# A two-layer graph network on one core: VectorE takes over squares and masked counts, ACT reads more single edges

## Chip, cores and metric

One Trainium2 chip, one core. The metric is the device time of one execution in microseconds (us), and the median of three runs is given. The profile is of one further execution.

## The reference, cut to what matters

100,000 nodes with 48 features, 25,000 edges sorted by their target node.

```python
h = max(layernorm(x), 0)
x = x + relu(segment_sum(edge_weight[:, None] * (h @ w)[src], dst, N) + b)      # layer 1
h = max(layernorm(x), 0)
tmp = concatenate([h[dst], h[src], edge_attr_32], axis=1)                       # 48 + 48 + 32
msg = max(tmp @ W1 + b1, 0) @ W2 + b2
x = x + segment_sum(msg, dst, N)                                                # layer 2
```

`layernorm` subtracts the mean over the 48 features and divides by the root of the variance plus 1e-5.

## The kernel before, in words

The edges are padded to 49 groups (NG) of 4 tiles (GT) of 128 edges, 196 tiles. One partition holds one edge of a tile. There are three stages.

**Layer 1** (`one`). For each group POOL gathers the source rows of x, one indirect DMA for each tile (line 299), 12 groups ahead (AHEAD1). DVE centres the rows: sum (414), difference `xc` (415). ACT squares them (516), DVE sums the squares to `var` (420), ACT takes the root (520), DVE makes the reciprocal (442) and the weighted rows `wh` (446). PE spreads the target ids over the partitions (626); DVE compares them with the ids of the column (410) into `same`, which marks equal targets, and PE multiplies `wh` by it (633), so that each edge holds the sum of all earlier and own edges of its target within the group. ACT copies the sums (526), PE multiplies them by w (641), ACT copies counts and totals (532, 533). An edge that is the first of its target in the group is the lead; the others add into spare rows. To find it, DVE counts, masked by `earlier`, the equal edges in the same tile (433), and ACT counts those in earlier tiles of the group with three copies that accumulate (566). POOL then adds the group's totals to `agg` in DRAM, four indirect DMAs (331). The adds of a group wait until those of the group before have landed (`layer.added`).

**Source sums** (`src2`), the middle stage. POOL gathers the rows of `agg` at the source ids (307) into `summed_src`, a ring of 8 groups (RING): before its first gather of group g it waits until `src2.centred` has passed g - 7, that is until group g - 8 is centred. DVE adds them to the rows of x (468), centres, and normalises. Between the groups the same engines make all nodes of the middle table: 28 chunks of 672 KB, spread over the first 38 groups (`chunks(g)`, PACE). For a chunk SyncE loads a piece of `agg` and of x, ACT copies max(agg, 0) to three PSUM banks (580), DVE adds x in three pieces (456), SyncE stores it to `mid` and, 18 chunks later, copies it to the output.

**Layer 2** (`two`) gathers the target rows of `mid` (315), 7 groups ahead, centres and normalises them, transposes all 128 features, multiplies by W1 and W2, sums over `same` as before, and adds to the output (331).

**Rows read singly.** Each gather is an instruction of POOL (rows of lines 299, 307, 315). Some tiles are not gathered but read edge by edge, 128 small DMAs of 192 bytes (line 230): the last tile of some groups by SyncE (BY_SP1, BY_SP2), the last but one of others by ACT (BY_ACT1, BY_ACT2), which issues 16 rows in each turn from turn 3 on, 10 of them before its copy of the sums and 6 behind it in layer 1, 7 and 9 in layer 2. `begins_of` loads the row offsets into registers first. `by_pool` says which tiles POOL gathers, `landed` counts what a group waits for.

The order on each engine is the order of the program; nothing is planned at run time. In the middle stage ACT's order in turn g is square(g), the relu copies of g's chunk, root(g - 1); DVE's is group g up to `xc`, the chunk's additions, variance(g - 1), normal(g - 2).

Of the kernel before, what the change touches and what calls it, by code (L numbers as in the profile page):

```python
# [4 lines left out]
N, D, E = 100000, 48, 25000  # L5
DE, HID = 32, 128
P = 128
GT = 4
# [23 lines left out]
BY_ACT1, FROM1, TURN1 = (13, 21, 29, 37, 45), 3, 16  # L32

BY_ACT2, FROM2, TURN2 = (13, 21, 29, 37, 45), 3, 16
# [6 lines left out]
def gnn_kernel(nc, x, ids, dst_rows, ew, ea, w, b, w1, b1, w2, b2, out):  # L41
# [14 lines left out]
    with ExitStack() as ctx:  # L56
# [14 lines left out]
        earlier = sb("earlier", [P, P])  # L71
# [30 lines left out]
        xc = sb("xc", [P, 4, GT, D])  # L102
        sq = sb("sq", [P, 4, GT, D])
        total = sb("total", [P, GT])
        var = sb("var", [P, 4, GT])
        std = sb("std", [P, 4, GT])
        rstd = sb("rstd", [P, 2, GT])
        scale = sb("scale", [P, GT])
        scratch = sb("scratch", [P, GT, P], bf16)
        scalar_scratch = sb("scalar_scratch", [P, sum(range(GT)) * P], bf16)  # L110
        n_tile = sb("n_tile", [P, GT])
        n_tiles = sb("n_tiles", [P, 2, GT])
# [41 lines left out]
        class Layer:  # L154

            def __init__(self, n):
# [3 lines left out]
                self.squared = sem(f"squared{n}")  # L160
# [12 lines left out]
        read_by_sp1, read_by_sp2 = sems("read_by_sp1_", len(BY_SP1)), sems("read_by_sp2_", len(BY_SP2))  # L173
        read_by_act1, read_by_act2 = sems("read_by_act1_", len(BY_ACT1)), sems("read_by_act2_", len(BY_ACT2))
# [28 lines left out]
        def by_pool(layer, t):  # L203
            g, k = divmod(t, GT)
            if layer is one:
                return not (k == GT - 1 and g in BY_SP1 or k == GT - 2 and g in BY_ACT1)
            return not (layer is two and (k == GT - 1 and g in BY_SP2 or k == GT - 2 and g in BY_ACT2))
# [86 lines left out]
        def _(pool):  # L294
# [53 lines left out]
            for t in range(NT):  # L348
                gather_src(t)
# [12 lines left out]
        def _(dve):  # L362
# [14 lines left out]
            while n < P:  # L377
# [6 lines left out]
                   nc.vector.tensor_scalar(earlier[:, :], count_up[:, :], lane[:, 0:1], None, ALU.is_lt),  # L384
                   *[nc.vector.tensor_scalar(spare[:, t:t + 1], lane[:, :], float(NPAD + t * P), None, ALU.add) for t in range(GT)],
                   nc.vector.memset(ones[:, :], 1.0), nc.vector.memset(eps[:, :], EPS),
                   nc.vector.memset(n_tiles[:, :, 0:1], 0.0), nc.vector.memset(wh[:, :, :, D:D + 1], 1.0))
# [25 lines left out]
            def centre(layer, g, rows):  # L413
                passed(nc.vector.tensor_reduce(total[:, :], rows, AX.X, ALU.add))  # L414
                nc.vector.scalar_tensor_tensor(out=xc[:, g % 4, :, :], in0=over_features(total[:, :]), scalar=-1.0 / D,  # L415
                                               in1=rows, op0=ALU.mult, op1=ALU.add).then_inc(layer.centred, 1)

            def variance(layer, g):
                dve.wait_ge(layer.squared, g + 1)
                nc.vector.tensor_reduce(var[:, g % 4, :], sq[:, g % 4, :, :], AX.X, ALU.add).then_inc(layer.var_ready, 1)  # L420

            for g in range(NG):
# [14 lines left out]
                variance(one, g)  # L437
                dve.wait_ge(spread_used, g + 1)
                dve.wait_ge(one.std_ready, g + 1)
                passed(away,  # L440
                       nc.vector.tensor_tensor(n_before[:, :], n_tile[:, :], n_tiles[:, g % 2, :], ALU.add),
                       nc.vector.reciprocal(rstd[:, g % 2, :], std[:, g % 4, :]))
                passed(nc.vector.scalar_tensor_tensor(out=lead[:, :], in0=n_before[:, :], scalar=0.0, in1=offset[:, :],
                                                      op0=ALU.is_equal, op1=ALU.mult),
                       nc.vector.tensor_tensor(scale[:, :], rstd[:, g % 2, :], weight[:, tiles(g)], ALU.mult))
                nc.vector.scalar_tensor_tensor(out=wh[:, g % 2, :, 0:D], in0=xc[:, g % 4, :, :], scalar=0.0,  # L446
                                               in1=over_features(scale[:, :]), op0=ALU.max, op1=ALU.mult).then_inc(one.h_ready, 1)
# [11 lines left out]
            def normal(layer, g, rows):  # L459
                dve.wait_ge(layer.std_ready, g + 1)  # L460
                passed(nc.vector.reciprocal(rstd[:, g % 2, :], std[:, g % 4, :]))
                nc.vector.scalar_tensor_tensor(out=rows, in0=xc[:, g % 4, :, :], scalar=0.0, in1=over_features(rstd[:, g % 2, :]),  # L462
                                               op0=ALU.max, op1=ALU.mult).then_inc(layer.h_ready, 1)

            for g in range(NG + 2):
                if g < NG:
                    dve.wait_ge(src2.gathered[g % RING], landed(src2, g))
                    passed(nc.vector.scalar_tensor_tensor(out=from_src(g), in0=summed_src[:, g % RING, :, :], scalar=0.0,
                                                          in1=from_src(g), op0=ALU.max, op1=ALU.add))
                    centre(src2, g, from_src(g))  # L470
# [244 lines left out]
```

## Time and profile before

| | us |
|---|---|
| median of 3 runs | 1467.42 (1466.41 to 1467.68) |
| the profiled execution, its own time | 1470.26 |
| its span | 1467.6 |
| POOL busy | 1156.8 (79%) |
| PE busy | 834.5 (57%) |
| DVE busy | 576.0 (39%) |
| ACT busy | 320.7 (22%) |
| POOL's adds, layer 1 and layer 2 | 308.1 and 308.8, 196 each |
| POOL's gathers, three stages | 176.9 (181), 187.1 (196), 175.6 (180) |

How to read it: an engine's busy time leaves out what only its queue does, such as issuing DMAs and loading registers; "ACTq" and "SPq" rows show those. "Idle before" is the time an engine stood still ahead of an instruction, with what ended it; "issue" means that nothing in the profile was waited for. In the trace layer 1 runs from the start to about 611 us, the source sums' gathers from 611.1 to 857.7, layer 2's from 858.0 to the end.

### The profile page before, as it was taken

To read this page: it belongs to the slowest core of one execution; us is meant where nothing else is said; L and a number is where in the kernel's file an instruction comes from. 1 tells how busy PE (TensorE), PEld (TensorE's weight loads), DVE (VectorE), ACT (ScalarE), POOL (GpSimd) and SP (SyncE) were. 2 spreads that over 40 slices of the span, in tenths; PEclk is the share of its full clock that TensorE was granted. 3 is DMA by queue.
4 is the path that set the end of the run, shared out by engine and by line. 5 is a ranking of instruction groups with operands and counts; after the bars stand their busy time and mean duration, and the time that the engine had idled before them with its cause. 6 is when DMAs were issued, how large, how long until landed. Compare 5 with 4: busy or idle time off the path is not lost.

```text
span 1467.6 us, 17843 instructions
## 1 busy us (share of the span) xinstructions
PE 834.5 (57%) x2452; PEld 440.9 (30%) x2452; DVE 576.0 (39%) x2027; ACT 320.7 (22%) x968; POOL 1156.8 (79%) x953
## 2 busy tenths in 40 slices
PE   4666767654553453100000019999888878786894
PEld 1323333222221121000000015555454444453452
DVE  5454544433243343155656443333343323332331
ACT  2222222222121121033333112112222211111120
POOL 6788878888888888677777777888888888888885
PEclk9666556656565566555555557557888866767666
DMA  8622454222222222379989941222222222222222
GB/s 345 237 17 25 84 63 58 18 16 17 17 16 17 16 17 15 89 254 327 328 322 406 328 124 18 18 17 17 17 17 17 17 17 17 17 17 17 17 16 10
DMA packets 129111, 125.60 MB, mean 86 GB/s; under 512 B 101467, under 2 KB 111023, under 8 KB 128992
## 3 DMA queue, kind: packets, MB, share of 16 engines
q0 software_dynamic: 74272, 23.38, 19.4%
q1 hardware_dynamic: 25736, 94.72, 17.5%
q10 hardware_dynamic: 28984, 6.37, 2.2%
q14 instruction: 100, 0.82, 0.2%
q8 instruction: 19, 0.31, 0.1%
HBM read 76.02 MB, written 67.63 MB: 98 GB/s over the span
## 4 chain that ended last, share of the span: by engine, by line
POOL 58%; issue 18%; DMA 13%; PE 6%; ACT 2%; DVE 1%; ACTq 0%; POOLq 0%; DVEq 0%
POOL out_rows L331 17%; POOL agg L331 16%; POOL summed_src L307 12%; POOL cat L315 7%; DMA agg<-tot,row 6%; DMA out_rows<-tot,row 5%; POOL cat L299 5%; PE ps_sum L633 4%; PE ps_dst L626 1%; ACT scalar_scratch L566 1%; PE ps_out L641 1%; PE ps_hid L673 0%; DMA cat<-mid,idx 0%; DMA cat<-in_x,idx 0%; PE ps_hid L670 0%
## 5 line engine op out<-in xcount | busy, mean ns | idle before, releaser
L331 POOL DMA_INDIRECT agg<-tot,row x196 | 308.1, 1572 | 65.3 <-issue 58.0
L331 POOL DMA_INDIRECT out_rows<-tot,row x196 | 308.8, 1576 | 64.2 <-issue 58.9
L633 PE MATMUL ps_sum<-same,wh 128*49 128x512 f32 (+3 forms) x392 | 215.6, 726 | 249.3 <-DVE wh L446 249.3
L307 POOL DMA_INDIRECT summed_src<-agg,idx x196 | 187.1, 955 | 61.3 <-issue 59.1
L633 PE MATMUL ps_sum<-same,hid 128*128 128x512 f32 (+3 forms) x392 | 207.5, 700 | 43.3 <-ACT hid L614 43.3
L299 POOL DMA_INDIRECT cat<-in_x,idx x181 | 176.9, 977 | 58.5 <-issue 47.3
L315 POOL DMA_INDIRECT cat<-mid,idx x180 | 175.6, 976 | 54.9 <-issue 47.0
L666 PE MATMUL ps_catT<-ident,cat 128*128 128x128 f32 x196 | 38.1, 326 | 314.8 <-DVE cat L462 314.5
L410 DVE TENSOR_SCALAR same<-ps_dst,dst_col 128x128 f32<-128x128 f32 (+3 forms) x392 | 188.1, 541 | 0.1
L414 DVE TENSOR_REDUCE total<-cat 128x4 f32<-128x192 f32 x147 | 51.4, 350 | 347.4 <-DMA cat<-in_x,idx 178.0
L633 PEld LDWEIGHTS ps_sum<-same,wh 128*49 128x49 f32 x392 | 70.3, 194 | 383.9 <-DVE wh L446 244.7
L420 DVE TENSOR_REDUCE var<-sq 128x4 f32<-128x192 f32 x147 | 51.0, 347 | 296.7 <-ACT sq L516 296.7
L526 ACT ACTIVATE sumT<-ps_sum 49x512 f32<-49x512 f32 (+1 forms) x98 | 58.2, 594 | 485.1 <-PE ps_sum L633 476.8
L633 PEld LDWEIGHTS ps_sum<-same,hid 128*128 128x128 f32 x392 | 112.2, 301 | 139.7 <-issue 78.5
L626 PE MATMUL ps_dst<-dst_line,ident 49*128 49x512 f32 x196 | 135.5, 778 | 0.0
L641 PEld LDWEIGHTS ps_out<-w_sb,sumT 49*128 49x128 f32 (+1 forms) x784 | 111.5, 211 | 76.9 <-ACT sumT L526 60.0
L666 PEld LDWEIGHTS ps_catT<-ident,cat 128*128 128x128 f32 x196 | 25.4, 166 | 319.8 <-issue 277.1
L641 PE MATMUL ps_out<-w_sb,sumT 49*128 49x49 f32 (+1 forms) x784 | 113.9, 292 | 3.6 <-ACT sumT L526 3.6
L516 ACT ACTIVATE sq<-xc 128x192 f32<-128x192 f32 x147 | 53.0, 361 | 241.1 <-DVE xc L415 241.1
L673 PEld LDWEIGHTS ps_hid<-w_sb,catT 128*128 128x128 f32 x392 | 67.2, 259 | 49.8 <-ACT catT L611 28.8
L673 PE MATMUL ps_hid<-w_sb,catT 128*128 128x128 f32 x392 | 79.3, 365 | 0.0
L670 PE MATMUL ps_hid<-b_sb,ones 1*128 1x512 f32 x98 | 70.4, 805 | 0.0
(62 smaller groups left out, 671.4 us busy)
## 6 DMA issues: line engine op xcount, KB each, us to landing
cat<-mid SPq DMA_DIRECT2D x1408, 0.2 KB
cat<-in_x SPq DMA_DIRECT2D x1280, 0.2 KB
agg<-node_x SPq DMA_DIRECT2D x28, 672.0 KB
node_agg<-agg SPq DMA_DIRECT2D x28, 672.0 KB, 6.9
mid<-node_x SPq DMA_DIRECT2D x28, 672.0 KB, 4.5
out_rows<-mid SPq DMA_DIRECT2D x28, 672.0 KB, 12.6
node_x<-in_x SPq DMA_DIRECT2D x24, 672.0 KB, 8.8
cat<-in_x ACTq DMA_DIRECT2D x640, 0.2 KB
```

The lines of the kernel that those rows point to most:

```text
L299: pool.indirect_dma_start(cat[:, t, D:2 * D], None, x, bass.IndirectOffsetOnAxis(ap=idx[:, g, t % GT:t % GT + 1], axis=0))\
L307: pool.indirect_dma_start(summed_src[:, g % RING, t % GT, :], None, agg, bass.IndirectOffsetOnAxis(ap=idx[:, g, t % GT:t % GT + 1], axis=0))\
L315: pool.indirect_dma_start(cat[:, t, 0:D], None, mid, bass.IndirectOffsetOnAxis(ap=idx[:, g, c:c + 1], axis=0))\
L331: pool.indirect_dma_start(to, bass.IndirectOffsetOnAxis(ap=row[:, g * GT + t:g * GT + t + 1], axis=0), tot[:, slot, t * D:(t + 1) * D], No ...
L410: last = nc.vector.tensor_scalar(same_as(k, t), ps_dst[k % 2][:, 0:n], dst_col[:, g, t:t + 1], None, ALU.is_equal)
L526: nc.scalar.activation(sumT[0:height, g % 2, :], ps_sum[g % 2][0:height, :], ACT.Copy).then_inc(layer.sumT_ready, 1)
L626: nc.tensor.matmul(ps_dst[k % 2][:, :], ident[0:NG, g:g + 1].broadcast_to([NG, P]), dst_line[:, :], start=True, stop=True).then_inc(spread, 1)
L633: last = nc.tensor.matmul(ps_sum[g % 2][0:height, 0:n], left[:, t, :], same_as(k, t), start=t == GT - 1, stop=t == 0)
L641: last = nc.tensor.matmul(ps_out[g % 2][:, tile(t, width)], sumT[0:height, g % 2, tile(t)], right, start=True, stop=True)
L666: last = nc.tensor.transpose(ps_catT[:, tile(t)], cat[:, g * GT + t, :], ident[:, :])
L670: nc.tensor.matmul(ps_hid[:, :], ones[:, :], b1_sb[:, :, :].rearrange("a t n -> a (t n)"), start=True, stop=False)
L673: last = nc.tensor.matmul(ps_hid[:, tile(t)], catT[:, tile(t)], w1_sb[:, :], start=False, stop=t == GT - 1)
```

## The change

- DVE makes the squares, `xc` times `xc` over 48, right behind `xc`, and sums them at once; ACT keeps the root. Rings of `xc`, `var` and `std` shrink from four to two, `sq` to one.
- In layer 1 DVE's masked counts go over all columns up to a tile's own (128, 256, 384 and 512, with `earlier` widened by ones), and ACT's three accumulating copies go.
- In layers 1 and 2 DVE normalises first and compares afterwards. PE's sums therefore wait for the compare (`compared`, `spread_used`).
- In the middle stage DVE normalises group g - 1 in turn g, not g - 2, and ACT's order is root(g), eight single rows, then the relu copies.
- ACT reads 7 tiles in layer 1 (24 rows a turn, 14 before and 10 behind its copy of the sums), 2 tiles of `agg` in the middle stage (8 rows a turn, turns 0 to 31), 6 tiles in layer 2 (20 rows a turn: 7, 10, 3).
- In layer 1 `load_ahead` moves from behind the square to the end of the turn.

```diff
-BY_ACT1, FROM1, TURN1 = (13, 21, 29, 37, 45), 3, 16
-BY_ACT2, FROM2, TURN2 = (13, 21, 29, 37, 45), 3, 16
+BY_ACT1, FROM1, TURN1 = (12, 17, 23, 28, 33, 39, 44), 3, 24
+BY_ACT2, FROM2, TURN2 = (12, 19, 25, 31, 38, 44), 3, 20
+BY_ACTS, TURNS = (18, 34), 8
...
             for t in range(NT):
-                gather_src(t)
+                if by_pool(src2, t):
+                    gather_src(t)
...
             def centre(layer, g, rows):
                 passed(nc.vector.tensor_reduce(total[:, :], rows, AX.X, ALU.add))
-                nc.vector.scalar_tensor_tensor(out=xc[:, g % 4, :, :], in0=over_features(total[:, :]), scalar=-1.0 / D,
+                nc.vector.scalar_tensor_tensor(out=xc[:, g % 2, :, :], in0=over_features(total[:, :]), scalar=-1.0 / D,
                                                in1=rows, op0=ALU.mult, op1=ALU.add).then_inc(layer.centred, 1)
-            def variance(layer, g):
-                dve.wait_ge(layer.squared, g + 1)
-                nc.vector.tensor_reduce(var[:, g % 4, :], sq[:, g % 4, :, :], AX.X, ALU.add).then_inc(layer.var_ready, 1)
+                dve.wait_ge(layer.centred, g + 1)
+                passed(nc.vector.scalar_tensor_tensor(out=sq[:, :, :], in0=xc[:, g % 2, :, :], scalar=1.0 / D, in1=xc[:, g % 2, :, :],
+                                                      op0=ALU.mult, op1=ALU.mult))
+                nc.vector.tensor_reduce(var[:, g % 2, :], sq[:, :, :], AX.X, ALU.add).then_inc(layer.var_ready, 1)
+            def inverse(layer, g):
+                dve.wait_ge(layer.std_ready, g + 1)
+                passed(nc.vector.reciprocal(rstd[:, g % 2, :], std[:, g % 2, :]))
...
                 centre(one, g, from_src(g))
-                away = nc.vector.tensor_tensor(offset[:, :], dst_col[:, g, :], spare[:, :], ALU.subtract)
+                inverse(one, g)
+                passed(nc.vector.tensor_tensor(scale[:, :], rstd[:, g % 2, :], weight[:, tiles(g)], ALU.mult),
+                       nc.vector.tensor_tensor(offset[:, :], dst_col[:, g, :], spare[:, :], ALU.subtract))
                 wait(dve, one.summed, g - 1)
+                nc.vector.scalar_tensor_tensor(out=wh[:, g % 2, :, 0:D], in0=xc[:, g % 2, :, :], scalar=0.0,
+                                               in1=over_features(scale[:, :]), op0=ALU.max, op1=ALU.mult).then_inc(one.h_ready, 1)
                 compare(g, g).then_inc(compared, 1)
                 for t in range(GT):
+                    n = (t + 1) * P
+                    first = P * t * (t + 1) // 2
                     last = nc.vector.scalar_tensor_tensor(
-                        out=scratch[:, t, :], in0=ps_dst[g % 2][:, t * P:(t + 1) * P], scalar=dst_col[:, g, t:t + 1],
-                        in1=earlier[:, :], op0=ALU.is_equal, op1=ALU.mult, accum_out=n_tile[:, t:t + 1])
+                        out=scratch[:, first:first + n], in0=ps_dst[g % 2][:, 0:n], scalar=dst_col[:, g, t:t + 1],
+                        in1=earlier[:, GE - n:GE], op0=ALU.is_equal, op1=ALU.mult, accum_out=n_before[:, t:t + 1])
...
-            for g in range(NG + 2):
...
+            for g in range(NG):
+                dve.wait_ge(src2.gathered[g % RING], landed(src2, g))
...
+                if n < GT:
+                    dve.wait_ge(read_by_acts[BY_ACTS.index(g)], 16 * P)
...
+                centre(src2, g, from_src(g))
                 for c in chunks(g):
                     node_chunk(c)
-                if 0 <= g - 1 < NG:
-                    variance(src2, g - 1)
-                if 0 <= g - 2:
-                    normal(src2, g - 2, from_src(g - 2))
+                if g >= 1:
+                    normal(src2, g - 1, from_src(g - 1))
...
                 centre(two, g, from_dst(g))
+                normal(two, g, from_dst(g))
                 wait(dve, two.summed, g - 1)
                 compare(NG + g, g).then_inc(spread_used, 1)
-                variance(two, g)
-                normal(two, g, from_dst(g))
...
             for g in range(NG):
-                square(one, g)
-                load_ahead(g - AHEAD1)
-                act.wait_ge(compared, g + 1)
-                for t in range(1, GT):
-                    nc.scalar.activation(scalar_scratch[:, t * (t - 1) // 2 * P:t * (t + 1) // 2 * P], same_as(g, t)[:, 0:t * P],
-                                         ACT.Copy, accum_out=n_tiles[:, g % 2, t:t + 1])
                 root(one, g)
                 begins = x_begins(g)
-                x_rows(g, begins, 0, 10)
+                x_rows(begins[:14])
                 sums(one, g, D + 1)
-                x_rows(g, begins, 10, 6)
+                x_rows(begins[14:])
                 total1(g)
+                load_ahead(g - AHEAD1)
...
-            for g in range(NG + 1):
-                if g < NG:
-                    square(src2, g)
-                    for c in chunks(g):
-                        relu_chunk(c)
-                if g >= 1:
-                    root(src2, g - 1)
+            def sum_rows(g):
+                for tile, first, n in turn(g, 0, TURNS, len(BY_ACTS)):
+                    t = BY_ACTS[tile] * GT + GT - 1
+                    read_rows(act, src_tile(t), first, n, src_rows[:, tile, :], agg, read_by_acts[tile])
+            act.wait_ge(one.added, 16 * NT)
+            for g in range(NG):
+                root(src2, g)
+                sum_rows(g)
+                for c in chunks(g):
+                    relu_chunk(c)
...
             for g in range(NG):
-                square(two, g)
                 root(two, g)
...
-                mid_rows(g, begins, 0, 7)
+                mid_rows(begins[0:7])
...
-                mid_rows(g, begins, 7, 9)
+                mid_rows(begins[7:17])
                 sums(two, g, HID)
+                mid_rows(begins[17:])
...
             def node_sums(layer, k, g, left, height):
+                if layer is one:
+                    pe.wait_ge(compared, k + 1)
+                else:
+                    pe.wait_ge(spread_used, k + 1)
```

`turn(g, start, rows, n_tiles)` gives the pieces (tile, first row, count) of ACT's turn g.

## Rows read from the trace of the kernel before

**Rows 1.** The page: engine totals over the span, and shares of the last chain

```profile
PE 834.5 (57%) x2452; PEld 440.9 (30%) x2452; DVE 576.0 (39%) x2027; ACT 320.7 (22%) x968; POOL 1156.8 (79%) x953
...
POOL 58%; issue 18%; DMA 13%; PE 6%; ACT 2%; DVE 1%; ACTq 0%; POOLq 0%; DVEq 0%
```

**Rows 2.** Stretches: busy PE, PEld, DVE, ACT, POOL; PEclk, DMA share, GB/s

```profile
500.00:600.00 100.00, 44.94 (x126) 20.47 (x126) 34.30 (x154) 20.31 (x77) 79.86 (x60) 0.60 0.24 16
...
700.00:800.00 100.00, 0.00 (x0) 0.00 (x0) 58.39 (x159) 32.89 (x84) 75.85 (x80) 0.50 0.95 351
...
1200.00:1300.00 100.00, 80.22 (x247) 46.80 (x247) 32.03 (x88) 18.35 (x39) 81.07 (x63) 0.67 0.24 17
```

**Rows 3.** The page's groups: POOL's adds and gathers, busy, mean ns, idle before

```profile
L331 POOL DMA_INDIRECT agg<-tot,row x196 | 308.1, 1572 | 65.3 <-issue 58.0 <-DMA agg<-tot,row 6.7 <-ACT tot L533 0.6
...
L307 POOL DMA_INDIRECT summed_src<-agg,idx x196 | 187.1, 955 | 61.3 <-issue 59.1 <-DMA agg<-tot,row 1.8 <-DVE xc L415 0.3
...
L299 POOL DMA_INDIRECT cat<-in_x,idx x181 | 176.9, 977 | 58.5 <-issue 47.3
```

**Rows 4.** The chain that ended last, in order of time: landings of adds

```profile
195.60 4.65 DMA agg<-tot,row
...
443.57 3.14 DMA agg<-tot,row
```

**Rows 5.** Timeline of ACT and DVE in one turn of layer 1

```profile
91.61 1.86 ACTq L230 DMA_DIRECT2D cat<-in_x  x6
...
95.26 0.29 ACT L520 ACTIVATE std<-var,eps 128x4 f32<-128x4 f32 x1
...
95.92 3.39 ACTq L230 DMA_DIRECT2D cat<-in_x  x10
...
96.21 0.36 DVE L446 SCALAR_TENSOR_TENSOR wh<-xc,scale 128x192 f32<-128x192 f32 x1
...
97.28 1.92 DVE L410 TENSOR_SCALAR same<-ps_dst,dst_col 128x128 f32<-128x128 f32 x4
```

**Rows 6.** Timeline of PE and ACT at the first turn with rows

```profile
52.92 4.50 PE L633 MATMUL ps_sum<-same,wh 128*49 128x512 f32 x8 [3.16 <-DVE wh L446]
...
55.67 4.35 ACTq L230 DMA_DIRECT2D cat<-in_x  x10
...
60.12 0.59 ACT L526 ACTIVATE sumT<-ps_sum 49x512 f32<-49x512 f32 x1 [8.31 <-issue]
```

**Rows 7.** Lines 533 and 331: min/median/max ns, first and last start

```profile
L533 ACT ACTIVATE tot<-ps_out x49: 325/325/326, 28.6 to 596.0; 128x192 f32<-128x192 f32 x49
...
L331 POOL DMA_INDIRECT agg<-tot,row x196: 1542/1562/1754, 64.7 to 607.7; - x196
```

**Rows 8.** Timeline of POOL, DVE and ACT: group 25 of the source sums

```profile
737.14 1.02 POOL L307 DMA_INDIRECT summed_src<-agg,idx  x1 [0.30 <-issue]
...
747.65 0.36 DVE L468 SCALAR_TENSOR_TENSOR cat<-summed_src,cat 128x192 f32<-128x192 f32 x1 [1.69 <-DMA summed_src<-agg,idx]
...
748.43 0.42 DVE L415 SCALAR_TENSOR_TENSOR xc<-total,cat 128x192 f32<-128x192 f32 x1
...
749.15 0.53 ACT L580 ACTIVATE ps_sum<-node_agg 128x448 f32<-128x448 f32 x1
...
749.78 0.62 DVE L456 TENSOR_TENSOR node_x<-ps_sum,node_x 128x448 f32<-128x448 f32 x1 [0.93 <-ACT ps_sum L580]
...
751.38 0.34 DVE L420 TENSOR_REDUCE var<-sq 128x4 f32<-128x192 f32 x1
...
751.64 0.17 DVE L461 RECIPROCAL rstd<-std 128x4 f32<-128x4 f32 x1
...
752.30 0.36 DVE L468 SCALAR_TENSOR_TENSOR cat<-summed_src,cat 128x192 f32<-128x192 f32 x1
```

**Rows 9.** A stretch of 8 us while the output copies run

```profile
846.00:854.00 8.00, 0.00 (x0) 0.00 (x0) 2.25 (x8) 0.56 (x2) 6.12 (x7) 0.50 1.01 337
```

**Rows 10.** SyncE's queue in the same 8 us

```profile
845.98 8.09 SPq L230 DMA_DIRECT2D cat<-mid  x13
```

More of the change, by code:

```diff
@@ L204, in by_pool @@
             g, k = divmod(t, GT)
+            if layer is src2:
+                return not (k == GT - 1 and g in BY_ACTS)
             if layer is one:
@@ L459, in normal @@
             def normal(layer, g, rows):
[L460 to L462 removed]
+                inverse(layer, g)
+                nc.vector.scalar_tensor_tensor(out=rows, in0=xc[:, g % 2, :, :], scalar=0.0, in1=over_features(rstd[:, g % 2, :]),
                                                op0=ALU.max, op1=ALU.mult).then_inc(layer.h_ready, 1)
[L465 to L470 removed]
+            for g in range(NG):
+                dve.wait_ge(src2.gathered[g % RING], landed(src2, g))
+                n = sum(by_pool(src2, t) for t in range(g * GT, (g + 1) * GT))
+                x1 = [nc.vector.scalar_tensor_tensor(out=from_src(g)[:, 0:n, :], in0=summed_src[:, g % RING, 0:n, :], scalar=0.0,
+                                                     in1=from_src(g)[:, 0:n, :], op0=ALU.max, op1=ALU.add)]
+                if n < GT:
+                    dve.wait_ge(read_by_acts[BY_ACTS.index(g)], 16 * P)
+                    x1 += [nc.vector.scalar_tensor_tensor(out=from_src(g)[:, n, :], in0=src_rows[:, BY_ACTS.index(g), :],
+                                                          scalar=0.0, in1=from_src(g)[:, n, :], op0=ALU.max, op1=ALU.add)]
+                passed(*x1)
+                centre(src2, g, from_src(g))
                 for c in chunks(g):
                     node_chunk(c)
[L473 to L476 removed]
+                if g >= 1:
+                    normal(src2, g - 1, from_src(g - 1))
+            normal(src2, NG - 1, from_src(NG - 1))
             dve.wait_ge(consts_loaded, 16 * (3 + GT))
@@ L534, in total1, with turn, x_rows @@
                     .then_inc(one.tot_ready, 1)
-            def x_begins(g):
-                tile, done = divmod((g - FROM1) * TURN1, P)
-                if g < FROM1 or tile >= len(BY_ACT1):
-                    return []
-                return begins_of(act, src_tile(BY_ACT1[tile] * GT + GT - 2), done, TURN1, x)
-            def x_rows(g, begins, first, n):
-                tile, done = divmod((g - FROM1) * TURN1, P)
-                if begins:
+            def turn(g, start, rows, n_tiles):
+                row, end = max(0, g - start) * rows, min(n_tiles * P, (g - start + 1) * rows)
+                parts = []
+                while row < end:
+                    n = min(end - row, P - row % P)
+                    parts.append((row // P, row % P, n))
+                    row += n
+                return parts
+            def x_begins(g):
+                begins = []
+                for tile, first, n in turn(g, FROM1, TURN1, len(BY_ACT1)):
+                    line = src_tile(BY_ACT1[tile] * GT + GT - 2)
+                    begins += [(tile, first + k, begin) for k, begin in enumerate(begins_of(act, line, first, n, x))]
+                return begins
+            def x_rows(begins):
+                for tile, first, begin in begins:
                     t = BY_ACT1[tile] * GT + GT - 2
-                    read_from(act, begins[first:first + n], done + first, cat[:, t, D:2 * D], x, read_by_act1[tile])
+                    read_from(act, [begin], first, cat[:, t, D:2 * D], x, read_by_act1[tile])
             def load_ahead(n):
```

57 lines of the change are left out of this document (21 added, 36 removed).

## The prediction

> **What bounds the kernel now.** I read the engine totals of the page first, then the three stages one at a time. POOL is busy for 79% of the span, and in the chain that ended last POOL and its issue gaps hold 76% of the path [rows 1]. The stretches say it stage by stage: POOL is busy 80 to 81 us of every 100 in both layers and 76 in the source sums between them, while DVE and ACT reach 58 and 33 us at most [rows 2]. The missing fifth is no waiting: a gather has a mean of 0.955 to 0.977 us and an add 1.572 us, and behind each stands an issue gap of 0.30 us [rows 3]. So one gather taken from POOL is worth at most 0.977 + 0.30 = 1.28 us, or 0.955 + 0.30 = 1.255 us between the layers. The reader should also see the one thing that POOL can be held by and is not: the ring of eight source buffers. In the middle stage its gather of group g needs group g-8 centred by DVE.
>
> **What the change takes from POOL.** Fifteen tiles of 128 edges are read row by row by ACT where ten were: 7 for 5 in layer 1, 2 for none between, 6 for 5 in layer 2. That is five gathers: 2 x 1.28 + 2 x 1.255 + 1 x 1.28 = 6.35 us. Not all of it arrives. The adds of a group wait until those of the group before have landed. Landing takes 3.14 us in quiet stretches and 4.65 us near 195 us [rows 4]; a last add plus one gather cover 1.57 + 0.30 + 1.28 = 3.15 us. The new list leaves only one gather between groups 14 and 15, at about 230 us, which exposes up to 1.5 us; two gathers there, as now, expose 0.2 us. I put the loss at 0.6 us of the 2.56, bounds 0 and 1.5. Layer 1 gives 2.0 us, layer 2 gives 1.3 us. The middle stage gives its 2.5 us only if POOL stays the bound there, and that is where I look for the trouble.
>
> **Layer 1.** DVE now makes the squares (192 elements, as xc: 0.36 us, with the wait on itself 0.40), the variance right behind, and masked counts over 1280 columns in place of 512. ACT loses squares and copies and issues 24 rows a turn for 16. Ten rows took 3.39 us, six 1.86 us, and 0.66 us pass from the start of the root to the first row [rows 5]. New turn of ACT, counted from its root: DVE's product with xc starts 0.95 us later, and the compare 0.3 us behind it takes 1.92 us [rows 5], so it ends at some 3.15; PE's sums take 4.50 [rows 6], so they are copied at 7.7. The first 14 rows (0.66 + 4.8 = 5.5) hide under this. The last ten, 3.2 us, do not; PE's product is done before them, and with the two copies the next root starts at 7.7 + 3.2 + 0.35 = 11.3 us. POOL's turn is 11.2 us on average (4 x 1.87 + 131/46 x 1.28). The two run side by side, and ACT starts ahead: the first total stands at 28.9 us and is added at 64.7, and at the end the margin is still 6 us (596.3 against 607.7 less three adds of 1.87) [rows 7]. Forty turns that are 0.1 us too long, and 0.4 us more in eleven turns with a load, cost some 8 us of a lead of 36. So nothing; if the cover were gone, each 0.1 us a turn would cost 3.7 us. The late groups are held by gathers, not by this loop, and their way from xc to total keeps its length (11.3 us by the same pieces, about 12 now). I take 0 for layer 1.
>
> **Layer 2.** Twenty rows a turn go 7, 10 and 3. The three (1.0 us) stand between copying the sums and the next root, where the square and the variance stood before, 0.36 us each and two waits; the seven stand where seven stood; the ten (3.2 us) fit under PE's sums, which take over 4 us as in layer 1. PE is less than fully busy beside POOL there (80 of 100 us [rows 2]) and POOL's turn is 4 x 1.87 + 3.3 x 1.28 = 11.7 us. The compare leaves the way from xc to total. I take 0.
>
> **The middle stage.** Here 8 rows a turn stand on ACT between root(g) and the relu copies that DVE waits for in the same turn. Before, ACT did square, relu, root, and DVE's chunk turn was 4.65 us, 747.65 to 752.30 [rows 8]: room under POOL's 5.02 us (4 x 1.255). Now the parts stand in series: sum, total, xc, square and variance, 1.93 us (xc starts at 0.78, square and variance 0.40 each, 0.35); 0.04 to ACT; T for root and eight rows; then 0.63 us from the first relu to the first addition, 1.60 for three additions, 0.66 for inverse and normal [rows 8]. Together 4.86 + T. A turn without a chunk costs the larger of DVE's 2.5 us and T. Do rows hold back ACT's other work at all? Yes: near 57 us PE had its sums ready at 57.42, but ACT copied them at 60.12, right behind its tenth row (55.67 + 4.35 = 60.02) [rows 6]. T is 0.66 + 8 x 0.34 = 3.38 us by the quiet rows [rows 5].
>
> Of turns 0 to 31, which carry the rows, 23 have a chunk, and turn 0 ends with the gather of group 1. A group is ready for DVE some 10 us after its first gather starts (737.14 to 747.65, group 25) [rows 8]. So DVE begins group 32 at 10.0 + 5.0 + 23 x (4.86 + T) + 8 T = 126.8 + 31 T after the start of the stage. POOL may issue group 40 when that group is centred, 1.2 us later, and then has 36 gathers left, 45.2 us. The stage ends at 173.2 + 31 T for POOL. With T = 3.38 that is 278.0 us; now it is 246.6: 187.1 busy and 59.5 of gaps [rows 3]. **The stage grows by 31.4 us**, the two gathers saved included. What hides behind it stays hidden: DVE ends its last chunk (turn 37) at 126.8 + 31 T + 28 = 260, 18 us before POOL's end; 19 copies of 688 KB to the output follow, 39 us at the 337 GB/s of [rows 9]; the first adds of layer 2, which wait for them, come 28 gathers, 35 us, behind POOL's end, 14 us later than needed.
>
> T is the open price. From below: 0.45 us for fewer numbers to load and 8 x 0.31 = 2.48 give 2.93, +17 us. From above: with the DMA engines full (share 1.01 [rows 9]) SyncE issued only 13 rows in 8.09 us, 0.62 us each [rows 10], and the stage between the layers runs at a share of 0.95 [rows 2]: T = 5.6, +100 us. ACT's ten rows at 55.67 lie between, 0.43 us each [rows 6]: T = 4.1, +53 us. I take the quiet price since a longer stage moves the same bytes at a lower share, and keep the rest for the range.
>
> The sum: 1467.4 - 2.0 - 1.3 + 31.4 = **1495 us**. The durations are of one profiled execution, 1470.3 us with a span of 1467.6; the median of three runs is 1467.4, 0.2% under it. The differences are worked out inside the profiled execution and added to the median.
>
> **A page's rule beside this.** The Trainium skill, "DMA: Bandwidth & Descriptors", section "Rules for kernel authors", says that spreading DMAs over the issuing engines brings no bandwidth and saves only sequencer issue time. By it alone the change is worth POOL's five issues, 1461.1 us; the trace agrees about POOL, but shows in the rows near 57 us that the issue time comes back on ACT, 128 issues for one.
>
> **The rivals.**
> (a) *The rows do not reach POOL.* Place: the middle stage. If ACT got through a row in under some 0.21 us, or the relu copies got past them, T stayed under 2.4 us and the ring never filled; all savings arrive: 1467.4 - 2.0 - 1.3 - 2.5 = 1461.6 us. It decides at 173.2 + 31 T = 246.6. For it: POOL waits on nothing of DVE now, DVE idles at each gather. Against it: 0.31 us is the least that a batch of rows cost each [rows 5], and the copy at 60.12 shows the blocking. Chance 0.10 (with a middling case of within 0.2% at 0.03, where T comes out at 2.4 to 2.6).
> (b) *Rows at crowded prices.* T of 4 to 5.6: 1514 to 1564 us, centre 1525. SyncE's rows speak for it, the falling share against. Chance 0.22.
> (c) *ACT's longer turn of layer 1 holds POOL.* If ten open rows cost 0.5 us each in place of 0.32, the turn is 13.1 us, 1.9 longer than POOL's; over 37 turns that is 70 us against a lead of 36: 34 us more, 1529 us with the middle stage. Against: the quiet batch of ten took 3.39 us [rows 5]. Chance 0.03.
> (d) *DVE's added squares hold POOL's descriptor work.* 147 squares of 0.36 us at most, 53 us: 1467.4 - 5.8 + 53 = 1515 us alone. Against: POOL's gathers of the middle stage have a mean of 0.955 us beside three such operations a turn, and 0.977 us in layer 1 beside two [rows 3]. Chance 0.02.
> The Trainium skill, "SBUF — State Buffer", section "SBUF: two separate sides", describes (d): a DVE operation with two SBUF inputs and a GpSimd operation that reads SBUF lock each other out. The trace shows next to none of it.
>
> **How the numbers follow.** The forecast has 0.60, (a) 0.10, no change 0.03, the slower rivals 0.27. The range runs from 1480 (T = 2.93) to 1545 (T near 5.0): it leaves out (a), the no-change case and the upper end of (b). A measurement of this kernel tells 0.2%, 2.9 us, from no change. Slower by more holds 0.87, faster 0.10, same 0.03.
>
> **What would show it.** Right: POOL waits for DVE's xc before source gathers, first between groups 22 and 26 and then nearly every turn until about 40, 25 to 35 us in all; DVE waits about 4 us for relu in each of the first chunk turns, against 0.93 now; eight rows in 2.5 to 2.8 us each turn; the middle stage 270 to 290 us long; both layers shorter by 1 to 3 us. Wrong: no POOL wait on xc, or waits on tot or row in layer 1; rows well over 0.4 us; relu copies that start before the eighth row.

## The result and the profile after

The changed kernel takes 1522.55 us (median of 4 runs, 1520.04 to 1523.86), the kernel before 1467.55 us: a ratio of 1.0371, 95% interval 1.0353 to 1.0389. It is slower by 55 us, where 1495 (1480 to 1545) was forecast.

The stages, in the profiled executions: layer 1 from the start of the span to POOL's first gather of the source sums, that stage to POOL's first gather of layer 2, and layer 2 to the end of POOL's last add.

| us | before | after | difference | forecast |
|---|---|---|---|---|
| layer 1 | 611.1 | 615.5 | +4.4 | -2.0 |
| source sums | 246.9 | 293.6 | +46.7 | +31.4 |
| layer 2 | 603.2 | 602.1 | -1.1 | -1.3 |

The three differences add up to 50.0 us and not to 55, because the two profiled executions took 1520.04 and 1470.26 us, one below and one above the median of its kernel.

The page of the kernel after, totals and shares of the chain (answers to [rows 1]):

```profile
PE 817.4 (54%) x2452; PEld 434.9 (29%) x2452; DVE 677.3 (45%) x2127; ACT 218.4 (14%) x526; POOL 1150.6 (76%) x948
...
POOL 52%; issue 18%; DMA 12%; ACTq 7%; DVE 7%; PE 2%; ACT 2%; POOLq 0%; DVEq 0%
```

ACT's busy time fell from 320.7 to 218.4 us, and yet its queue, "ACTq", now stands on the path with 7%: issuing rows and loading their offsets is not counted as busy. DVE is on the path too, with 7% after 1%. The stretches (columns as in [rows 2]; the middle one is of 40 us):

```profile
500.00:600.00 100.00, 44.90 (x125) 20.33 (x125) 43.65 (x154) 8.59 (x26) 79.94 (x60) 0.59 0.24 15
740.00:780.00 40.00, 0.00 (x0) 0.00 (x0) 16.92 (x47) 7.39 (x17) 21.68 (x23) 0.50 0.59 203
1200.00:1300.00 100.00, 84.36 (x254) 49.17 (x255) 33.11 (x92) 16.69 (x32) 80.92 (x63) 0.66 0.23 17
```

In both layers POOL is as busy as before. In the middle it is busy 54% in place of 76%, the DMA engines 0.59 in place of 0.95, and neither DVE nor ACT is busy half of the time. None of them is busy all the time: the engines wait for one another. POOL's waits in the middle stage say for whom (us in total, times, longest):

```profile
POOL summed_src L310 <- DVE xc L421: 54.6, 16, 4.5
POOL summed_src L310 <- issue: 54.0, 177, 0.3
```

Sixteen waits on the centring, 54.6 us, where there was one of 0.3. Two are short (0.3 us ahead of group 19, 0.5 at 720.6 us ahead of group 21); the first long one is 4.4 us ahead of group 22, and the last ends at 863.7 us, ahead of group 40. One turn of DVE and ACT with a chunk, turn 6, from the timelines (answers to [rows 8]):

```profile
667.41 0.35 DVE L475 SCALAR_TENSOR_TENSOR cat<-summed_src,cat 128x192 f32<-128x192 f32 x1
...
669.04 0.35 DVE L426 TENSOR_REDUCE var<-sq 128x4 f32<-128x192 f32 x1
...
674.38 0.62 DVE L464 TENSOR_TENSOR node_x<-ps_sum,node_x 128x448 f32<-128x448 f32 x1 [4.99 <-ACT ps_sum L590]
...
675.99 0.17 DVE L430 RECIPROCAL rstd<-std 128x4 f32<-128x4 f32 x1
...
676.47 0.35 DVE L475 SCALAR_TENSOR_TENSOR cat<-summed_src,cat 128x192 f32<-128x192 f32 x1
```

```profile
669.42 0.30 ACT L526 ACTIVATE std<-var,eps 128x4 f32<-128x4 f32 x1 [3.27 <-DVE var L426]
670.58 3.06 ACTq L233 DMA_DIRECT2D src_rows<-agg  x8
673.74 0.55 ACT L590 ACTIVATE ps_sum<-node_agg 128x448 f32<-128x448 f32 x1 [4.01 <-issue]
```

The turn is 9.06 us, 667.41 to 676.47. It has the parts of the forecast: 2.01 from the sum to the root (1.97 forecast), T = 4.32 from the root to the relu copy (3.38), 0.64 to the first addition (0.63), 1.61 for three (1.60), 0.48 to the next sum (0.66). T is the one that is clearly longer. The eight rows are 3.06 us of it, with 2.7 taken; the root and the load of eight offsets ahead of them take 1.16, with 0.66 taken. The load has a row of its own (min/median/max ns), first between 620 and 860 us, then the last load of eight in layer 1:

```profile
L224 ACTq TENSOR_LOAD <-src_line x32: 725/1080/1327, 627.0 to 855.8; - x32
...
L224 ACTq TENSOR_LOAD <-src_line x1: 738/738/738, 480.1 to 480.1; - x1
```

In the trace of before the same instruction stands with 16 offsets, for all of layer 1 and for the turn of [rows 5]:

```profile
L221 ACTq TENSOR_LOAD <-src_line x40: 1221/1226/4716, 50.9 to 508.9; - x40
...
L221 ACTq TENSOR_LOAD <-src_line x1: 1223/1223/1223, 94.6 to 94.6; - x1
```

So the load of [rows 5] began at 94.6, 0.7 us ahead of the root at 95.26, and more than half of it does not show between root and first row. In the middle stage ACT is idle ahead of the root, the load begins with the root, and all of it shows. It is also dearer here than in layer 1: the ten loads that follow a turn without a chunk took 0.73 to 0.82 us, the 22 that follow a turn with one 1.02 to 1.33.

Layer 1's turns on ACT, start of the root in turns 4 and 28:

```profile
65.52 0.30 ACT L526 ACTIVATE std<-var,eps 128x4 f32<-128x4 f32 x1
...
337.43 0.30 ACT L526 ACTIVATE std<-var,eps 128x4 f32<-128x4 f32 x1
```

That is 11.33 us a turn over 24 turns, as worked out (11.3). POOL never waits for it: a group's totals stand 30 us or more ahead of its adds up to group 41. What POOL waits for more than before are landings. Its waits ahead of layer 1's adds, each less the 0.30 of issue, sum to 12.9 us after 5.5, and the longest is here (POOL and ACT's queue):

```profile
231.10 1.54 POOL L334 DMA_INDIRECT agg<-tot,row  x1 [0.30 <-issue]
232.95 1.02 POOL L302 DMA_INDIRECT cat<-in_x,idx  x1 [0.31 <-issue]
238.16 1.56 POOL L334 DMA_INDIRECT agg<-tot,row  x1 [4.20 <-DVE row L456]
```

```profile
232.38 0.41 ACTq L573 DMA_DIRECT2D cat<-in_ea  x1
```

The profile names DVE's `row`, but these are the adds of group 15, whose row was ready at 192; the instruction that ended at 238.1 belongs to a later group and only happened to end then. The other thing that these adds wait for is the landing of group 14's, 7.1 us behind the start of its last add. The same wait carries its right name in experiment 2. (A wait of 1.35 us at 77.06 is named after ACT's total in the same way; that total had been ready for 39 us.) ACT issued a load of 448 KB 1.3 us behind group 14's last add.

### The profile page after: what moved, and what is told of

Its sections match the earlier page's. It is cut to its first block, busy times and chain, and to the rows that moved or that the text cites. A ratio compares the mean times of both kernels' runs of the same rounds, so it can differ in the third digit from the quotient of the medians.

```text
span 1517.6 us, 18772 instructions
## 1 busy us (share of the span) xinstructions
PE 817.4 (54%) x2452; PEld 434.9 (29%) x2452; DVE 677.3 (45%) x2127; ACT 218.4 (14%) x526; POOL 1150.6 (76%) x948
## 4 chain that ended last, share of the span: by engine, by line
POOL 52%; issue 18%; DMA 12%; ACTq 7%; DVE 7%; PE 2%; ACT 2%; POOLq 0%; DVEq 0%
POOL agg L334 18%; POOL out_rows L334 18%; POOL cat L318 8%; POOL cat L302 6%; ACTq L233 6%; DMA out_rows<-tot,row 5%; DMA agg<-tot,row 5%; DVE node_x L464 3%; POOL summed_src L310 2%; ACTq L224 2%; PE ps_sum L650 1%; ACT ps_sum L590 1%; ACT std L526 1%; DVE sq L424 1%; DVE xc L421 1%
## 5 line engine op out<-in xcount | busy, mean ns | idle before, releaser
L650 PE MATMUL ps_sum<-same,wh 128*49 128x512 f32 (+3 forms) x392 | 206.8, 700 | 262.0 <-issue 248.3
L310 POOL DMA_INDIRECT summed_src<-agg,idx x194 | 184.7, 952 | 110.4 <-DVE xc L421 54.6
L650 PE MATMUL ps_sum<-same,hid 128*128 128x512 f32 (+3 forms) x392 | 203.5, 690 | 41.4 <-ACT hid L626 41.4
L318 POOL DMA_INDIRECT cat<-mid,idx x179 | 174.8, 976 | 54.6 <-issue 47.6
L430 DVE RECIPROCAL rstd<-std 128x4 f32<-128x4 f32 x147 | 25.6, 174 | 341.0 <-ACT std L526 341.0
L639 PE MATMUL ps_dst<-dst_line,ident 49*128 49x512 f32 x196 | 127.6, 736 | 0.0
L449 DVE SCALAR_TENSOR_TENSOR scratch<-ps_dst,dst_col,earlier 128x128 bf16<-128x128 f32 x196 | 95.8, 546 | 0.0
L690 PEld LDWEIGHTS ps_hid<-w_sb,catT 128*128 128x128 f32 x392 | 71.7, 274 | 51.5 <-ACT catT L623 32.0
L690 PE MATMUL ps_hid<-w_sb,catT 128*128 128x128 f32 x392 | 84.4, 382 | 0.0
L526 ACT ACTIVATE std<-var,eps 128x4 f32<-128x4 f32 x147 | 43.7, 297 | 282.5 <-DVE var L426 236.9
```

Of the source, the lines that this page charges most:

```text
L310: pool.indirect_dma_start(summed_src[:, g % RING, t % GT, :], None, agg, bass.IndirectOffsetOnAxis(ap=idx[:, g, t % GT:t % GT + 1], axis=0))\
L318: pool.indirect_dma_start(cat[:, t, 0:D], None, mid, bass.IndirectOffsetOnAxis(ap=idx[:, g, c:c + 1], axis=0))\
L449: last = nc.vector.scalar_tensor_tensor(out=scratch[:, first:first + n], in0=ps_dst[g % 2][:, 0:n], scalar=dst_col[:, g, t:t + 1], in1=ear ...
L639: nc.tensor.matmul(ps_dst[k % 2][:, :], ident[0:NG, g:g + 1].broadcast_to([NG, P]), dst_line[:, :], start=True, stop=True).then_inc(spread, 1)
L650: last = nc.tensor.matmul(ps_sum[g % 2][0:height, 0:n], left[:, t, :], same_as(k, t), start=t == GT - 1, stop=t == 0)
L690: last = nc.tensor.matmul(ps_hid[:, tile(t)], catT[:, tile(t)], w1_sb[:, :], start=False, stop=t == GT - 1)
```

## The experiments

All kernels compute everything, so each time is that of the full work. "The kernel before" ran beside each set.

**1. The relu copies first.** One line moves:

```diff
             for g in range(NG):
                 root(src2, g)
-                sum_rows(g)
                 for c in chunks(g):
                     relu_chunk(c)
+                sum_rows(g)
```

> Edit: in the middle stage ACT issues its eight rows behind the relu copies of the turn, not ahead of them; the same rows, the same number. Theory (the series root, rows, relu, additions makes DVE's turn longer than POOL's, and the ring of eight groups passes that on to POOL): DVE's chunk turn falls from 8.8 to about 5.5 us, now set by ACT's own work (0.2 + 1.4 + 1.1 + 2.9), the average over 32 turns is near POOL's 5.0, the waits of POOL on xc go from 54.6 us to under 5, the stage from 293 to 244-250 us, the time to 1472-1480 us. Rival 1 (it is the number of rows on ACT, wherever they stand): 1510-1523. Rival 2 (the rows crowd the DMA engines or POOL's descriptors): no change, 1520-1524.

Measured: 1472.49 us, ratio 1.0028 (1.0017 to 1.0039). The middle stage takes 243.9 us. A turn with a chunk, from the timeline of DVE, then of ACT:

```profile
711.35 0.35 DVE L475 SCALAR_TENSOR_TENSOR cat<-summed_src,cat 128x192 f32<-128x192 f32 x1
...
714.13 0.62 DVE L464 TENSOR_TENSOR node_x<-ps_sum,node_x 128x448 f32<-128x448 f32 x1 [0.87 <-ACT ps_sum L590]
...
716.21 0.30 DVE L475 SCALAR_TENSOR_TENSOR cat<-summed_src,cat 128x144 f32<-128x144 f32 x1
```

```profile
713.30 0.30 ACT L526 ACTIVATE std<-var,eps 128x4 f32<-128x4 f32 x1 [3.20 <-DVE var L426]
713.50 0.53 ACT L590 ACTIVATE ps_sum<-node_agg 128x448 f32<-128x448 f32 x1
...
714.68 3.70 ACTq L233 DMA_DIRECT2D src_rows<-agg  x8
718.43 0.30 ACT L526 ACTIVATE std<-var,eps 128x4 f32<-128x4 f32 x1 [3.47 <-DVE var L426]
```

Root to relu is 0.20 us in place of 4.32, DVE's turn 4.86 us. The eight rows cost ACT no less than before (3.70 us here, 3.14 on average after 2.84), but now they lie beside DVE's additions, and the next root starts when its variance is there. POOL's waits on the centring are one of 0.3 us. The same rows are read, and the loss is gone: it was their place, not their number or their traffic. What is left over the kernel before, some 4.5 us, is layer 1 (616.1 us in this trace after 611.1).

**2. No rows in the middle stage.**

```diff
-BY_ACTS, TURNS = (18, 34), 8
+BY_ACTS, TURNS = (), 8
```

> Edit: no rows by ACT in the middle stage, POOL gathers all 196 tiles; all else as changed. Theory: the stage returns to 246-247 us and all of its 46.7 us come back: 1475-1477 us; what stays over the time before (7-9 us) is layer 1. Rival (the new order root, relu or the squares on DVE lengthen the stage by themselves): over 1485 us.

Measured: 1477.93 us, ratio 1.0059 (1.0040 to 1.0078). The stage takes 247.1 us with 196 gathers, as before. The squares on DVE and the new order of normalising cost the stage nothing. This kernel is 5.4 us slower than that of experiment 1. Its stage is 3.2 us longer, for two gathers more, and its layer 1 took 620.5 us after 616.1, though layer 1's program is the same in both. In the five kernels that share that program (the changed one and experiments 1, 2, 4 and 5) layer 1 took 615.5 to 620.5 us, with 12.9 to 16.6 us of waits ahead of its adds; what sets one apart from the other is open. In this run the long wait of layer 1 is named as what it is:

```profile
240.14 1.56 POOL L334 DMA_INDIRECT agg<-tot,row  x1 [4.15 <-DMA agg<-tot,row]
```

**3. The split alone.** As 2, with ACT's tiles of before:

```diff
-BY_ACT1, FROM1, TURN1 = (12, 17, 23, 28, 33, 39, 44), 3, 24
+BY_ACT1, FROM1, TURN1 = (13, 21, 29, 37, 45), 3, 16
-BY_ACT2, FROM2, TURN2 = (12, 19, 25, 31, 38, 44), 3, 20
+BY_ACT2, FROM2, TURN2 = (13, 21, 29, 37, 45), 3, 16
```

> Edit: the new split of the work between DVE and ACT alone, with the ten tiles and sixteen rows a turn of before in layers 1 and 2 and no rows in the middle stage. Theory: the split hides behind POOL: 1466-1470 us, as before. If layer 1's 4.4 us come from the split or from the moved loads and not from the list of tiles: 1472-1477 us.

Measured: 1469.17 us, ratio 1.0006 (0.9996 to 1.0015), no difference. The waits ahead of layer 1's adds are 4.7 us. The 100 us of work that moved to DVE (680.8 us busy after 576.0) hide behind POOL.

**4. A ring of sixteen groups.**

```diff
-        summed_src = sb("summed_src", [P, RING, GT, D])
+        summed_src = sb("summed_src", [P, SRC_RING, GT, D])
...
-                    wait(pool, src2.centred, g - RING + 1)
+                    wait(pool, src2.centred, g - SRC_RING + 1)
```

with SRC_RING = 16, and its semaphores and slots likewise.

> Edit: the ring of source rows has sixteen groups in place of eight; rows and orders as changed. Theory: DVE stays as slow (chunk turns of 8.8-9.1 us), but POOL is held only from group 47 on; its gathers end near 868 us in place of 909, and then it waits for the last stored chunk of the middle table (about 894) and perhaps for the output copies: 10-15 us less in all, 1507-1515 us, with the waits on xc under 10 us. Rival (POOL's waits are not the ring): no change, 1520-1524 us, or the full 47 us back, which would mean that the chunks do not matter: 1476 us.

Measured: 1513.66 us, ratio 1.0308 (1.0289 to 1.0328). POOL's timeline: its last source gather, its first gather of layer 2, its first add to the output.

```profile
867.05 0.96 POOL L312 DMA_INDIRECT summed_src<-agg,idx  x1 [0.31 <-issue]
...
892.34 0.94 POOL L320 DMA_INDIRECT cat<-mid,idx  x1 [24.34 <-DMA mid<-node_x]
...
937.53 1.61 POOL L336 DMA_INDIRECT out_rows<-tot,row  x1 [10.17 <-DMA out_rows<-mid]
```

The source gathers end at 868 in place of 909, but only 9 us of the 41 reach the end: 24 us go into waiting for the last chunk and 10 into waiting for the copies to the output. POOL's waits on the centring fell from 54.6 to 11.2 us (under 10 expected). The ring was the path by which DVE's delay came to POOL; DVE and the chunks stayed late, and two other waits took its place. So a deeper ring does not mend the loop that is too slow.

**5. One tile.** Eight rows ahead of the relu copies in 16 turns, not 32.

```diff
-BY_ACTS, TURNS = (18, 34), 8
+BY_ACTS, TURNS = (18,), 8
```

> Edit to the changed kernel: one tile in place of two in the middle stage, so eight rows a turn in turns 0 to 15 only (group 18's tile), still ahead of the relu copies. POOL gathers one tile more. Theory (the loss counts only from the point where the ring of eight is full): up to group 23 as in the changed kernel, where POOL has waited about 9 us, then POOL is free: 26 groups of 5.02 us from there end the stage near 254 us in place of 293.3. The time is 1483 us, with 8-10 us of waits on xc. Half the rows cost a fifth of the loss. Rival (each row costs POOL the same, ring or not): half of the 46.7 us, 1499 us.

Measured: 1484.77 us, ratio 1.0102 (1.0087 to 1.0118). The middle stage takes 254.2 us. POOL's two long waits of the stage:

```profile
731.94 0.94 POOL L310 DMA_INDIRECT summed_src<-agg,idx  x1 [4.99 <-DVE xc L421]
...
740.96 0.94 POOL L310 DMA_INDIRECT summed_src<-agg,idx  x1 [4.33 <-DVE xc L421]
```

Half of the rows cost 7 us of the 47. The first sixteen slow turns are paid for the most part from the ring, the next sixteen in full. If each row cost the same wherever it stood, the time would be 1499 us.

**6 to 9. Where layer 1's gain went.** All have the relu copies first (experiment 1, 14.0 us of waits ahead of layer 1's adds, 1472.49 us), and each has one edit more.

**6.** ACT's five tiles of before, at 24 rows a turn:

```diff
-BY_ACT1, FROM1, TURN1 = (12, 17, 23, 28, 33, 39, 44), 3, 24
+BY_ACT1, FROM1, TURN1 = (13, 21, 29, 37, 45), 3, 24
```

> Base: the kernel with the relu copies first (1472.5 us). Edit: layer 1 reads the five tiles of the kernel before (groups 13, 21, 29, 37, 45) at 24 rows a turn. Two gathers more on POOL, +2.6 us. Theory A (the late landings of layer 1's adds between 230 and 310 us come from the list, which leaves one gather between groups 14 and 15): the waits on landings fall from 14 to some 5 us, layer 1 ends near 609-610, the time is 1465-1468 us. Theory B (they come from ACT's turn of 11.3 us, as long as POOL's, which puts each large load just behind a group's last add): the waits stay at 10-14 us, the time is 1472-1476 us. Theory C (24 rows a turn crowd the DMA engines): as B, but the landings are late outside 200-310 us too.

Measured: 1473.68 us, ratio 1.0041 (1.0027 to 1.0054), waits of 13.3 us. With the list of before the waits are as long in sum: theory A falls. The longest is 2.7 us.

**7.** One tile of the list moved, so that no two groups' adds have a single gather between them:

```diff
-BY_ACT1, FROM1, TURN1 = (12, 17, 23, 28, 33, 39, 44), 3, 24
+BY_ACT1, FROM1, TURN1 = (12, 17, 22, 28, 33, 39, 44), 3, 24
```

> Base: relu copies first. Edit: the third of ACT's seven tiles in layer 1 is in group 22 in place of 23, so that the groups 14 and 15 have two gathers between them and no place has one. Theory A: most of the 6-7 us of late landings go, 1466-1468 us. Theory B or C: only about 1.3 us of the one wait of 4.3 us goes and the place of it takes the rest, 1470-1472 us.

Measured: 1472.44 us, ratio 1.0035 (1.0021 to 1.0049), waits of 11.3 us. The longest wait falls from 4.3 to 2.5 us, and the time doesn't move by what can be told.

**8.** ACT's large loads earlier in the turn:

```diff
                 x_rows(begins[:14])
+                load_ahead(g - AHEAD1)
                 sums(one, g, D + 1)
                 x_rows(begins[14:])
                 total1(g)
-                load_ahead(g - AHEAD1)
```

> Base: relu copies first. Edit: in layer 1 ACT issues the large load of a turn behind its first 14 rows, some 6 us later in the turn than behind the totals, so at another place in POOL's turn. Theory B (phase of the loads against the adds): the landings behind a load return to 3-4 us, the waits of layer 1 fall from 14 to 5-8 us, the time is 1465-1468 us. Theories A and C: no change, 1471-1474 us.

Measured: 1468.14 us, ratio 0.9995 (0.9986 to 1.0004), waits of 9.6 us. Moving eleven loads within ACT's turn, by up to half of it, gives 4.4 us, though 9.6 us of waits are more than the 5 to 8 expected. (The first goes out at 159.5 us, 5.0 earlier than in experiment 1; in a turn of 11 us that is the place that the expectation calls 6 later.) Around group 14, ACT's queue and then POOL:

```profile
229.86 0.41 ACTq L573 DMA_DIRECT2D cat<-in_ea  x1
```

```profile
232.48 1.54 POOL L334 DMA_INDIRECT agg<-tot,row  x1 [0.30 <-issue]
234.33 1.02 POOL L302 DMA_INDIRECT cat<-in_x,idx  x1 [0.30 <-issue]
237.77 1.56 POOL L334 DMA_INDIRECT agg<-tot,row  x1 [2.42 <-DMA agg<-tot,row]
```

The load now goes out 2.6 us ahead of the last add, not 1.3 us behind it, and the landing takes 5.3 us in place of 7.1. In the trace of before, with a load 3.6 us ahead of the add, it took 5.1 us.

**9.** The five tiles of before, at 16 rows a turn:

```diff
-BY_ACT1, FROM1, TURN1 = (12, 17, 23, 28, 33, 39, 44), 3, 24
+BY_ACT1, FROM1, TURN1 = (13, 21, 29, 37, 45), 3, 16
```

> Base: relu copies first. Edit: layer 1 reads the five tiles of the kernel before at 16 rows a turn, as the kernel before did; two tiles in the middle stage and six in layer 2 stay. ACT's turn is some 10 us again. Layer 1 as in the run of the split alone (1469.2 us), less 2.5 us for the two tiles of the middle stage and 1.3 us for the sixth tile of layer 2: 1464-1467 us, the fastest so far, and faster than before by 0.1-0.3%. All theories expect this; if it is over 1469 us, the rows of the middle stage cost POOL something even when they are out of DVE's way.

Measured: 1467.92 us, ratio 1.0000 (0.9991 to 1.0009), waits of 5.9 us. That is 1 us above the range expected and 1 us under the bound at which the middle stage's rows would have been at fault: the middle stage keeps its 2.5 us (244.4 us), but layer 2's sixth tile gives nothing: 603.2 us as before, with a wait of 1.24 us at 1139 us, where its list leaves one gather between two groups' adds. Layer 1 is 0.6 us longer than before. Experiments 6 and 9 differ only in the 24 or 16 rows a turn: 1473.68 and 1467.92 us.

**10. All mended.** Relu copies first, loads behind the first 14 rows, and both lists even (group 22 for 23 in layer 1, 26 for 25 in layer 2):

> The relu copies first, ACT's large loads of layer 1 behind its first 14 rows, and lists that leave no place with a single gather between the adds (group 22 for 23 in layer 1, group 26 for 25 in layer 2). All fifteen tiles are read by ACT. From 1468.1 us with the early loads: 1.5 us less in layer 1, 1.0 us less in layer 2, so 1465-1467 us, 0.1-0.2% under the kernel before. If the late landings only move to another place, 1467-1469 us.

Measured: 1468.08 us beside 1470.40 for the kernel before on the same chip, ratio 0.9986 (0.9977 to 0.9995). It has the lowest ratio of the kernels run, 0.14% under the kernel before, but its interval overlaps those of experiments 8 and 9. The 1465 to 1467 us expected were worked out from runs beside which the kernel before took 1468.05 us; the ratio is in the 0.1 to 0.2% expected. The profiled execution does not show it: its stages of 613.8, 244.6 and 603.1 us add up to 1461.5, those of before to 1461.2. The wait at 1139 us is gone, the waits ahead of layer 1's adds are 9.0 us.

## Why the prediction was right, and where its sizes were off

**Where it bites.** The forecast put the loss into the middle stage, on the series sum, root, rows, relu, additions, and on the ring of eight groups. The trace shows that series, and the first long wait at group 22, where 22 to 26 was said. Experiment 1 removes the series and nothing else, and the loss goes; 4 and 5 show the ring as what passes it on. Several of the signs were undersized: 54.6 us of waits where 25 to 35 were said, 4.6 to 6.6 us of DVE's waits for relu where 4 was said, eight rows in 2.7 to 3.1 us, a stage of 293.6 us where 270 to 290 was said.

**What the 27.5 us between 1495 and 1522.55 are.** 15.3 are the middle stage, 6.4 are layer 1 and 0.2 layer 2; the rest, 5.6, lies between the profiled executions and the medians, and in rounding. The forecast holds by its range, which reached to a T near 5.

**The term that was mis-sized is T**, 3.38 us forecast. In the 23 turns with a chunk and rows it was 3.69 to 4.45, mean 4.02. The formula 173.2 + 31 T gives 293.6, the measured length, for T = 3.88. (The rest of a chunk's turn took 4.70 us where 4.86 stood in the sum, and DVE began group 1 11.3 us into the stage, not 15.0; so less than the mean T is needed.) Thirty-one times half a microsecond is the 15 us that the stage grew beyond the forecast. Of the 0.64 us that the mean is over 3.38, 0.43 lie between root and first row, 0.11 in the rows (2.83 where 2.72 was taken) and 0.10 between the last row and the relu copy, where nothing was taken. The first part is the load of the offsets. It was taken from the distance between root and first row, where more than half of the load lay ahead of the root, and scaled to eight; its own row, line 221, stood in the trace of before and was not read. A quiet load of eight (0.74 us, and 0.9 from root to first row) explains 0.24 of the 0.43. The rest is the dearer load behind a turn with a chunk; why it is dearer, no run shows.

**Layer 1.** ACT's turn came out as worked out, 11.3 us, and held nothing back: rival (c) did not happen. But 0 for the cover and 0.6 us for the landings was wrong; the landings cost 7.4 us more, and the stage grew by 4.4 where 2.0 less was forecast. The prediction looked for the loss in the list with a single gather, and took 0.2 us for the place that was there before, with two. POOL's row in the trace of before shows 0.6 over the gap there:

```profile
235.81 1.61 POOL L331 DMA_INDIRECT agg<-tot,row  x1 [0.90 <-DMA agg<-tot,row]
```

Experiment 6 shows as much waiting without the single gather. Two things matter more. One is when the large loads go out: experiment 8 moves only them and gets 4.4 us back. With a turn of 11.3 us beside POOL's 11.2, a load at the end of ACT's turn falls 0.8 to 2.7 us behind a group's last add eleven times running; with the turn of 10 us of before, the two drifted past each other. That this place is what makes it dear is not shown: in experiments 2 and 6 the loads ahead of groups 15 to 18 went out between 0.9 us ahead of the last add and 0.1 behind it, and the landings took as long (6.2 to 7.1 us), while in experiment 8 loads 0.25 us ahead of one and 0.3 behind the next led to no wait.

The other is the number of rows. With 24 a turn there are 1.1 to 2.6 us of waits at groups 1 to 7, in all nine kernels that have them, and none in the three with 16; the first large load goes out later, at 159 us or more in those with 24. POOL's first add of group 2, in experiments 6 and 9:

```profile
88.84 1.61 POOL L334 DMA_INDIRECT agg<-tot,row  x1 [1.88 <-DMA agg<-tot,row]
...
87.74 1.61 POOL L334 DMA_INDIRECT agg<-tot,row  x1 [0.30 <-issue]
```

So theory C, crowding by the rows, has a part in it. Experiments 6 and 9 put the 24 rows, and the longer turn that comes with them, at 5.8 us together. Whether it is the number of the rows or their place in POOL's turn is open.

**Layer 2.** Forecast -1.3, measured -1.1; but experiments 9 and 10 have 603.2 and 603.1 us with one gather fewer, as before. The list of the changed kernel gave 602.1 to 603.9 us in eight executions (experiment 5 left out), that of before 603.2 and 603.7. The gain of one gather is not to be told from this. The turn never held POOL, as said.

**The other rivals.** (a) needed T under 2.4. (b) was right in its time (1522 lies inside 1514 to 1564); its cause, dearer rows, is 0.11 us of the 0.64, and with the dearer loads 0.3. (d) is excluded by experiment 3: with all the squares on DVE the time is that of before, and a source gather of the changed kernel has a mean of 0.952 us after 0.955.

**The page's rule.** The Trainium skill, "DMA: Bandwidth & Descriptors", section "Rules for kernel authors", says that another issuing engine saves only issue time. The traces of experiments 1 and 2 agree: 243.9 and 247.1 us of the middle stage, where two gathers are worth 2.5 us. Where the issue time lands on ACT decided between a gain of that size and a loss of 47 us.

## What to carry to other kernels

Issuing small DMAs is work of the engine that issues them, though no busy time shows it: cost it with the queue's own rows, the register loads among them, and put it behind whatever another engine waits for in the same turn. When you price it from a trace, look at what lay under something else there. A ring of buffers hides a loop that is too slow for as long as the ring is deep, then passes on all of it, so compare the two loops' turns over the whole stage and not the first stalls. When transfers move to another engine, look at the landings that a third engine waits for: here both the rows a turn and the place of the large loads in the turn moved them.

## What the runs showed of the hardware that was not expected

- A register load on ACT took 0.57 to 0.85 us for 8 offsets (five in layer 1), 1.22 us for 16 (median of 40) and 1.7 us for 24; SyncE's of 32 took 2.18 us. In the middle stage the load of 8 had a median of 1.08 us where the rows stood ahead of the relu copies and of 0.86 us in experiment 1.
- Near 50 us, behind the stores to `agg` (DMA share 1.02 from 40 to 48 us), one load on ACT took 7.19 us and the 14 rows after it 6.55 us, 0.47 us each.
- From the start of a group's last add to its landing took 3.0 to 3.2 us in quiet stretches of the trace of before, 4.65 us near 195 us, and 7.0 us in experiment 2, where a transfer of 448 KB was issued at about the same time: the add itself, a gap, one gather and the wait before 240.14 us, 1.54 + 0.30 + 1.02 + 4.15 us.
- At group 2, near 88 us, no large load is near. The landing ahead of it took at most 4.5 us in the kernels with 16 rows a turn on ACT, and 5.85 to 6.15 us in eight of the nine with 24.
